# Transformer block with mixture of experts: batches written out, ones written once, VectorE's order and the residual chain's pieces changed

**Profile.** One profiled execution on the slowest core, in us unless ns is written; L12 is line 12 of the kernel. 1 busy time (PEld: TensorE's weight loads), 2 busy tenths in 40 slices (PEclk: granted clock), 3 DMA queues, 4 the chain that ended last, 5 costly groups with the idle time before them and its releaser, 6 DMA issues.

```text
span 1270.4 us, 23149 instructions
## 1 busy us (share of the span) xinstructions
PE 1095.4 (86%) x6848; PEld 664.6 (52%) x6880; DVE 868.0 (68%) x1908; ACT 588.7 (46%) x908; POOL 351.3 (28%) x572
## 2 busy tenths in 40 slices
PE   1578898999978989899997889898998798889997
PEld 0554333368765434337875533334887553333786
DVE  7678877546667877735756787774566778775565
ACT  3543554743353455572335255456334435557332
POOL 5232311133333221122423321121243323111242
PEclk9999999999988999999989899899998999999999
DMA  6373000000129000000025600000011920000002
GB/s 160 84 90 37 2 2 2 18 18 13 57 55 105 2 2 2 2 18 18 22 82 59 67 2 2 1 5 23 9 51 53 98 29 3 1 2 18 18 17 67
DMA packets 49968, 41.82 MB, mean 33 GB/s; under 512 B 9824, under 2 KB 49312, under 8 KB 49824
## 3 DMA queue, kind: packets, MB, share of 16 engines
q1 hardware_dynamic: 49824, 40.08, 18.1%
HBM read 19.74 MB, written 4.19 MB: 19 GB/s over the span
## 4 chain that ended last, share of the span: by engine, by line
PE 62%; DVE 15%; issue 13%; ACT 4%; POOL 3%; DMA 1%; SPq 1%; DVEq 0%; ACTq 0%; POOLq 0%
PE ps_main L1266 18%; PE ps_acc L1266 11%; PE ps_spare L1328 9%; PE ps_acc L1526 8%; PE ps_main L1500 6%; DVE mxa L1045 5%; PE ps_spare L1266 3%; ACT pexp L881 2%; PE ps_spare L1332 2%; PE ps_spare L1350 1%; DVE mpart L1061 1%; DVE mxb L1045 1%; POOL hd_lo L716 1%; DVE rb L1016 1%; DMA stage_w<-in_L_attn_w_dram 1%
## 5 line engine op out<-in xcount | busy, mean ns | idle before, releaser
L881 ACT ACTIVATE pexp<-ps_main 128x1024 f32<-128x1024 f32 (+3 forms) x384 | 295.8, 810 | 222.8 <-PE ps_main L1500 220.6
L1045 DVE TENSOR_REDUCE mxa<-ps_spare 128x1 f32<-128x512 f32 (+3 forms) x432 | 271.3, 664 | 49.7 <-PE ps_spare L1332 30.4
L1328 PE MATMUL ps_spare<-ks,qs 96*128 96x512 bf16 (+3 forms) x768 | 231.1, 339 | 65.1 <-DVE mxa L1045 50.6
L726 POOL TENSOR_SCALAR_AFFINE_SELECT pexp<-pexp 128x256 f32<-128x256 f32 x256 | 104.7, 413 | 450.4 <-ACT pexp L881 448.4
L1328 PEld LDWEIGHTS ps_spare<-ks,qs 96*128 96x128 bf16 x768 | 74.1, 98 | 249.6 <-DVE mxa L1045 141.2
L1500 PE MATMUL ps_main<-qs,ks 99*128 99x512 bf16 (+3 forms) x768 | 178.3, 330 | 4.0 <-ACT pexp L881 2.9
L1526 PE MATMUL ps_acc<-pexp,vt 128*32 128x512 f32 (+3 forms) x1536 | 168.2, 508 | 4.2 <-POOL pexp L726 4.1
L1045 DVE TENSOR_REDUCE mxb<-ps_spare 128x1 f32<-128x384 f32 (+3 forms) x176 | 109.7, 640 | 53.7 <-PE ps_spare L1332 51.0
L734 POOL TENSOR_TENSOR gu_lo<-sgm,gu_hi 128x512 fp32r<-128x512 f32 x64 | 83.1, 1298 | 197.3 <-ACT gu_hi L900 196.8
L900 ACT ACTIVATE gu_hi<-sgm 128x512 fp32r<-128x512 f32 x64 | 40.5, 632 | 168.0 <-DVE sgm L1247 155.7
L1332 PE MATMUL ps_spare<-causal,identb 128*128 128x128 bf16 x512 | 101.6, 225 | 0.0
(11 more groups left out here) (218 smaller groups left out, 2172.9 us busy)
## 6 DMA issues: line engine op xcount, KB each, us to landing
xr<-in_L_attn_x_dram SPq DMA_DIRECT2D x100, 128.0 KB, 2.1
qs<-qkT SPq DMA_DIRECT2D x96, 128.0 KB, 8.3
out_dram<-x SPq DMA_DIRECT2D x16, 256.0 KB, 2.4
ks<-qkT SPq DMA_DIRECT2D x48, 64.0 KB, 6.0
stage_w<-in_L_attn_w_dram SPq DMA_DIRECT2D x4, 512.0 KB, 6.4
stage_w<-in_L_attn_w_dram SPq DMA_DIRECT2D x1, 1024.0 KB, 6.6
stage_w<-in_L_ffn_gate_w_dram SPq DMA_DIRECT2D x1, 704.0 KB, 5.5
stage_w<-in_L_ffn_up_w_dram SPq DMA_DIRECT2D x1, 704.0 KB, 6.9
```

Of the source, the lines that this page charges most:

```text
L726: nc.gpsimd.affine_select(out=v, in_=v, compare_op=ALU.is_ge, fill=0.0, base=0, pattern=[[0, 2], [1, P]], channel_multiplier=-1)\
L881: nc.scalar.activation(pexp[:, n % 4, :, 0:w], ps_main[:, 2 * pr:2 * pr + 2, 0:w], ACT.Exp, scale=SCALE).then_inc(exp_done.sem, 1)
L1045: last = nc.vector.reduce_max(dst, ps_spare[:, bank_of(s), 0:nj * kn].rearrange("p (j n) -> p j n", j=nj), AX_X)
L1328: ins = nc.tensor.matmul(o, qs[0:SROWS, c, g * GH + j, (qt - c * CT) * P:(qt - c * CT + 1) * P], ks[0:SROWS, g, k0:k0 + kn], start=True, s ...
```

**Timings so far.**

- median of 3 runs: 1270.95 us (1267.92 to 1276.94)
- profiled execution: 1272.11 us, its span 1270.4 us, 23149 instructions
- busy: TensorE, VectorE, ScalarE, GpSimd: 86%, 68%, 46%, 28% of the span
- chain that ended last: PE 62%, DVE 15%, issue 13%, ACT 4%, POOL 3%
- instruction queues q8 and q14: 1.11 MB and 0.62 MB
- granted TensorE clock, 656 to 666 us (start of the third batch): 0.69
- granted TensorE clock, 666 to 676 us: 1.00
- TensorE busy, 712 to 800 us and 800 to 830 us: 80.22 of 88 us, 25.20 of 30 us
- ones for `ks` (L701, GpSimd): 4 times 3.507 us, from 94.7 to 1012.6 us

**Task.**

```
xn  = layernorm(x)
h   = rmsnorm(xn) * w;  q, k, v = h@w_q, h@w_k, h@w_v        # 16 query heads, 4 kv heads, 16 wide
q, k = rope(q), rope(k)
ao  = causal_softmax(q k^T / 4) v
x1  = xn + ao@w_o;  hm = rmsnorm(x1) * w
moe = sum over the top 2 of 8 experts of weight * (silu(hm@w1) * (hm@w3)) @ w2
g   = silu( ((silu(xn@fg * s) * (xn@fu * s)) @ fd) * s )     # 704 wide
out = x + (x1 + moe) * g
```

**Modification.** All engines' loops over batches are written out in Python, so the wait values are constants (TensorE's two versions each four times). The ones in `ks` are written in the first batch alone; so that nothing overwrites them, `gu_hi` and `gu_lo` move from `ks`'s memory into that of `pexp`. On VectorE, `part_rest(2j-2)` comes ahead of `rope(2j)`. In the plan the "turn" steps come one score step later; the residual is cut into three pieces (`resx`, `res`, `stt`), `hm` into two, and the pieces are spread over more score steps; the transposes of `hm` for the first half use one bank of `ps_acc`.

```diff
-        if kt == 1 and before:
+        if kt == 2 and before:
             plan.append(("turn", *before))
...
 BESIDE_SCORES = {
-    (0, 1, 2): [("ao", 0, 0)], (0, 1, 3): [("ao_lo", 0, 0)], (0, 1, 4): [("ao", 0, 1)], (0, 1, 5): [("ao_lo", 0, 1)],
-    (0, 1, 6): [("wo", 0, 0)], (0, 1, 7): [("res", 0, 0)],
-    (1, 1, 2): [("wo", 0, 1)], (1, 1, 3): [("res", 0, 1)], (1, 1, 5): [("r2", 0)], (1, 1, 6): [("hm", 0)],
-    (1, 1, 7): [("hmt", 0, 0)],
-    (2, 1, 0): [("hmt_lo", 0, 0)], (2, 1, 2): [("hmt", 0, 1)], (2, 1, 3): [("hmt_lo", 0, 1)], (2, 1, 5): [("lg", 0)],
-    (3, 1, 2): [("lt", 0), ("route", 0, 0)], (3, 1, 3): [("route", 0, 1)], (3, 1, 4): [("e", 0), ("route", 0, 2)],
-    (3, 1, 5): [("route", 0, 3)], (3, 1, 6): [("ct", 0), ("ct_out", 0)],
+    (0, 1, 3): [("ao", 0, 0)], (0, 1, 4): [("ao_lo", 0, 0)], (0, 1, 5): [("ao", 0, 1)], (0, 1, 6): [("ao_lo", 0, 1)],
+    (0, 1, 7): [("wo", 0, 0), ("resx", 0, 0)],
+    (1, 1, 0): [("res", 0, 0)], (1, 1, 1): [("stt", 0, 0)], (1, 1, 3): [("wo", 0, 1), ("resx", 0, 1)],
+    (1, 1, 4): [("res", 0, 1)], (1, 1, 5): [("stt", 0, 1)], (1, 1, 6): [("r2", 0)], (1, 1, 7): [("hm", 0, 0)],
+    (2, 1, 0): [("hm", 0, 1)], (2, 1, 3): [("hmt", 0, 0)], (2, 1, 4): [("hmt_lo", 0, 0)], (2, 1, 5): [("hmt", 0, 1)],
+    (2, 1, 6): [("hmt_lo", 0, 1)], (2, 1, 7): [("lg", 0)],
+    (3, 1, 3): [("lt", 0), ("route", 0, 0)], (3, 1, 4): [("route", 0, 1)], (3, 1, 5): [("e", 0), ("route", 0, 2)],
+    (3, 1, 6): [("route", 0, 3)], (3, 1, 7): [("ct", 0), ("ct_out", 0)],
 }
...
-            return ps_acc[:, {"ao": 1, "wo": 1 - n, "hmt": n, "lg": 1}[kind], :]
+            return ps_acc[:, {"ao": 1, "wo": 1 - n, "hmt": 1, "lg": 1}[kind], :]
...
-            with sp.Fori(0, B - 1) as b:
-                body(b, False)
-            body(B - 1, True)
+            for b in range(B):
+                body(b, b == B - 1)
...
-                    wait_apart(pool, out_sem.sem, out_sem.at(b, 0))
-                    wait_apart(pool, flo_done.sem, flo_done.at(b, TILES))
-                    wait_apart(pool, ra_done.sem, ra_done.at(b, TILES))
-                    nc.gpsimd.memset(ks[SROWS:SROWS + MROWS, :, :], 1.0).then_inc(ones_done.sem, 1)
+                    pool.wait_ge(flo_done.sem, flo_done.at(b, TILES))
+                    pool.wait_ge(ra_done.sem, ra_done.at(b, TILES))
+                    nc.gpsimd.memset(ks[SROWS:SROWS + MROWS, :, :], 1.0).then_inc(ones_done, 1)
...
-                    if j == TILES:
+                    if b == 0 and j == TILES:
                         ones_below_k()
...
-            with pool.Fori(0, B) as b:
+            for b in range(B):
                 body(b)
...
                     if 2 <= j <= TILES // 2 + 1:
                         part_low(2 * j - 3)
+                    if 1 <= j <= TILES // 2:
+                        part_rest(2 * j - 2)
                     if 2 * j < TILES:
                         rope(2 * j)
-                    if 1 <= j <= TILES // 2:
-                        part_rest(2 * j - 2)
...
+                def residual_x(c, u):
+
+                    i = c * CT + 2 * u
                     for n in (i, i + 1):
                         got_x(n)
                         nc.vector.tensor_scalar(x1[:, n, :], xr[:, n % 4, :], rstd[:, n:n + 1], nmr[:, n:n + 1],
                                                 ALU.mult, ALU.add).then_inc(x_used.sem, 1)
+
+                def residual(c, u):
+
+                    i = c * CT + 2 * u
                     dve.wait_ge(x_used.sem, x_used.at(b, i + 2))
                     dve.wait_ge(wo_ps.sem, wo_ps.at(b, 2 * c + u + 1))
                     v = x1[:, i:i + 2, :].rearrange("p t d -> p (t d)")
                     nc.vector.tensor_tensor(v, v, side("wo", c, u), ALU.add).then_inc(x1_done.sem, 1)
+
+                def residual_stats(c, u):
+
+                    i = c * CT + 2 * u
                     dve.wait_ge(x1_done.sem, x1_done.at(b, 2 * c + u + 1))
                     nc.vector.bn_stats(st6[:, 2 * u, :], x1[:, i, :])
                     last = nc.vector.bn_stats(st6[:, 2 * u + 1, :], x1[:, i + 1, :])
...
                             elif (g, c) == (2, 1):
-                                pe.wait_ge(hmlo_done.sem, hmlo_done.at(b, 1))
+                                pe.wait_ge(x1_done.sem, x1_done.at(b, 2))
```

More of the change, by code:

```diff
@@ L121 @@
     (0, "a"): [("last",)], (0, "b"): [("ao", 1, 0), ("ao_lo", 1, 0)],
[2 rows of a table removed]
+    (1, "b"): [("ao", 1, 1), ("ao_lo", 1, 1)], (2, "a"): [("wo", 1, 0), ("resx", 1, 0), ("res", 1, 0), ("stt", 1, 0)],
+    (2, "b"): [("wo", 1, 1), ("resx", 1, 1), ("res", 1, 1), ("stt", 1, 1)],
[1 row of a table added]
     (4, "a"): [("hmt", 1, 0), ("hmt_lo", 1, 0)], (4, "b"): [("hmt", 1, 1), ("hmt_lo", 1, 1)], (5, "b"): [("lg", 1)],
@@ L275, in shared @@
             return made
-        ((stage_w,), (qs, ks), (aoT_hi, aoT_lo, hm, x1, lgT, sgm, gu_hi, gu_lo)) = shared(
+        ((stage_w,), (qs, ks), (aoT_hi, aoT_lo, hm, x1, lgT, sgm)) = shared(
             [("stage_w", [P, SLOTS, 2048], F32)],
@@ L280, in build @@
             [("aoT_hi", [P, KD, CH], F32R), ("aoT_lo", [P, KD, CH], F32R),
-             ("hm", [P, CT, D], F32), ("x1", [P, TILES, D], F32), ("lgT", [NE, CHUNKS, CH], F32), ("sgm", [P, 2, CH], F32),
-             ("gu_hi", [P, 3, CH], F32R), ("gu_lo", [P, 3, CH], F32R)])
-        ((pexp,), (xn, sgf, hd_hi, hd_lo)) = shared(
+             ("hm", [P, CT, D], F32), ("x1", [P, TILES, D], F32), ("lgT", [NE, CHUNKS, CH], F32), ("sgm", [P, 2, CH], F32)])
+        ((pexp,), (xn, sgf, hd_hi, hd_lo), (_, gu_hi, gu_lo)) = shared(
             [("pexp", [P, 4, 2, CH], F32)],
             [("xn", [P, CT, D], F32), ("sgf", [P, 2, CH], F32),
-             ("hd_hi", [P, 2, CH], F32R), ("hd_lo", [P, 2, CH], F32R)])
+             ("hd_hi", [P, 2, CH], F32R), ("hd_lo", [P, 2, CH], F32R)],
+            [("below_gu", [P, CT, D], F32), ("gu_hi", [P, 3, CH], F32R), ("gu_lo", [P, 3, CH], F32R)])
         ((qkT,), (hmT_hi, hmT_lo)) = shared(
@@ L349, in build @@
         mpart_done = count("mpart_done", N_HALF)
-        ones_done = count("ones_done", 1)
+        ones_done = sem("ones_done")
         mrow_in = [count(f"mrow_in{n}", 16 * N_HALF // 2) for n in range(2)]
@@ L696, in ones_below_k @@
                     pool.wait_ge(w_lo_done, len(staged))
-                    pool.wait_ge(fin_done.sem, fin_done.at(b, 0))
-                    wait_apart(pool, out_sem.sem, out_sem.at(b, 0))
-                    wait_apart(pool, flo_done.sem, flo_done.at(b, TILES))
-                    wait_apart(pool, ra_done.sem, ra_done.at(b, TILES))
-                    nc.gpsimd.memset(ks[SROWS:SROWS + MROWS, :, :], 1.0).then_inc(ones_done.sem, 1)
-                    wait_apart(pool, ones_done.sem, ones_done.at(b, 1))
+                    pool.wait_ge(flo_done.sem, flo_done.at(b, TILES))
+                    pool.wait_ge(ra_done.sem, ra_done.at(b, TILES))
+                    nc.gpsimd.memset(ks[SROWS:SROWS + MROWS, :, :], 1.0).then_inc(ones_done, 1)
+                    pool.wait_ge(ones_done, 1)
                 rope(0)
@@ L901, in body @@
                     act_side(BESIDE_EXPERTS.get((n, "b"), []))
-            with act.Fori(0, B) as b:
+            for b in range(B):
                 body(b)
@@ L1181, in dve_side @@
                                 .then_inc(aolo_done.sem, 1)
+                        elif kind == "resx":
+                            residual_x(*at)
                         elif kind == "res":
                             residual(*at)
+                        elif kind == "stt":
+                            residual_stats(*at)
                         elif kind == "hm":
[L1185 to L1189, removed]
+                            c, u = at
+                            if u == 0:
+                                dve.wait_ge(r2_done.sem, r2_done.at(b, c + 1))
+                                if c:
+                                    dve.wait_ge(hmt_ps.sem, hmt_ps.at(b, c * KD))
+                            for t in (2 * u, 2 * u + 1):
                                 last = nc.vector.tensor_scalar(hm[:, t, :], x1[:, c * CT + t, :], r2[:, c, t:t + 1],
                                                                None, ALU.mult)
-                            last.then_inc(hm_done.sem, 1)
+                            if u:
+                                last.then_inc(hm_done.sem, 1)
                         elif kind == "hmt_lo":
@@ L1213, in dve_side @@
                             finish(*at)
-                def residual(c, u):
+                def residual_x(c, u):
                     i = c * CT + 2 * u
@@ L1253, in body @@
                 assert k[0] == DCHAIN, k[0]
-            with dve.Fori(0, B) as b:
+            for b in range(B):
                 body(b)
@@ L1383, in pe_side @@
                                 pe.wait_ge(hm_done.sem, hm_done.at(b, c + 1))
-                            elif c == 0:
-                                pe.wait_ge(ot_done.sem, ot_done.at(b, turn_of(2, 1)))
```

(8 more changed lines are left out.)

**Outcome.** New time over old: 0.9522, so faster.

The changed kernel takes 1210.19 us (median of 4 runs, 1209.31 to 1213.37) against 1270.66 us before (now the median of four runs): 60.5 us less, ratio 0.9522 (95% interval 0.9483 to 0.9561). Its profiled execution took 1210.49 us, the span is 1208.6 us.

The account below looks back on a forecast made before the run. TensorE and VectorE were taken to share the limit, alternating in the attention stages, with TensorE nearly full elsewhere. Terms 13 + 7 + 10 + 4 = 34 us took 1271 to 1237 us, range 1216 to 1257.

Parts of the forecast that it names:

- 2.5 us a batch for both: Attention stages: later turns and the residual chain's own steps together gain 2.5 us a batch, 10 us.
- residual chain: VectorE's chain through r2 and the norm behind it gets steps of its own; counted with the turn, 10 us together.
- the wait for ot: TensorE waits 7.8 us for the copied-out ot, which a turn one step later hides.
- the chain through r2: The chain runs through r2 and the norm behind it, which now get steps of their own.
- The batch's edge: Batch boundary: straight-line code removes 1.9 us idle and 2.5 us slow matmuls at three boundaries, 13 us.
- That unrolled code costs little more fetching: Instruction queues: 1.73 MB moved for 23,149 instructions, so the loop already refetches its body and unrolling adds little.
- The ones: GpSimd's memset coincides with a VectorE operation 3.55 us on the chain; first batch only saves three times 2.5 us, 7 us.
- Split ahead of rope: TensorE waits 26.9 us for rr; an earlier split gains 1 us a batch, 4 us, though rope is pushed back.
- The rival forecast of 1286 us: VectorE waits 2 us in four steps a batch, 32 us, rope limits, half other gains lost; slower by over 1%: 0.04.

**Why the prediction had the direction and missed the size.**

The forecast was 1237 us, 34 us less; measured were 1210.19 us, 60.5 us less, below the stated range. The direction was right, and each of the four parts paid; every one was put too small, and for two of them the place or the mechanism of the price was missed. The terms of the forecast beside what the runs give. The loops were tried by themselves on the kernel before (1271.35 us, run beside it); the other parts were taken back from the changed kernel, one at a time:

| part | foreseen | measured |
|---|---|---|
| loops over batches written out (foreseen at the batch's edge only) | 13 us | 21.7 us (1249.63 with this alone) |
| ones written once | 7 us | 11.9 us (1222.07 with them back) |
| turns later, residual and norm in short pieces | 10 us | 22.4 us (1232.62 with the old plan) |
| split ahead of rope | 4 us | 8.9 us (1219.04 with rope first) |
| sum | 34 us | 64.9 us; all together 60.5 us |

Each ratio to the kernel before is uncertain by some 0.4 to 0.6%, mostly by that kernel's own spread; the runs of each changed kernel lie within about 6 us of one another, so the parts of 9 and 12 us are known to a few us. The move of `gu_hi` and `gu_lo` to other memory was taken back in no run.

**The main cause.** The time came back because TensorE stands idle less between dependent pieces of work: 134.4 us instead of 175.0 us, 40.6 us less. The idle stretches cost twice, once themselves, and again because the granted clock is at half for a while behind some of them: over the same 6848 matmuls TensorE was busy 1074.2 us instead of 1095.4 us, 21.2 us less. The two are the 61.8 us by which the span is shorter. The mean granted clock rose from 0.972 to 0.993, which over the span is 35.6 us short of full speed before and 8.5 us after; the difference, 27 us, is an upper bound of the clock's share, since TensorE was partly idle in those stretches. No part of the change alone gives it; the largest are the loops written out (21.7 us) and the short pieces of the residual and norm (18.1 us come back when only they are put together again, at their new places).

**The term that was most mis-sized** was "2.5 us a batch for both", later turns and residual chain: 22.4 us for four batches, 5.6 each. The prediction looked for the price in the wait for ot (7.8 us) and in the chain through r2. The first was near in size: with the turn alone put back 8.7 us came back. The failed step was the residual chain, for which that left some 2 us: with the residual and norm alone in one piece the kernel took 1228.31 us, 18.1 more (the two overlap by some 4 us). Its price was not in the chain through r2 but between the row maxima: a residual in one piece keeps VectorE from them for 2.15 us; both PSUM banks stay full, TensorE waits 1.5 to 1.7 us, and behind that the granted clock falls (0.70 over 4 us behind the first residual, 0.50 behind the second). With the residual in one piece, TensorE was busy 27.6 us in the stage of the second half's group 1 against 23.4 us for the same work in three pieces, and the stage took 31.8 instead of 25.6 us. The prediction reckoned the clock's price at the batch's edge and nowhere else; in the kernel before the granted clock was 0.90 in this stage too.

**The batch's edge** (1.9 us idle and 2.5 us of slow matmuls at each of three) was right: both are gone with the loops written out alone. In that kernel the stage with the edge is shorter by 2.1 to 2.2 us, three times, and the projections behind an edge by 1.8 to 2.4 us: 13 us together. The failed step was that writing the loops out acts only there. Another 1.1 to 2.3 us a batch came from the stage of the maxima, up to 0.3 us from most attention stages, and 0.9 us from the first batch's projections. The queue instructions that work out wait values are gone as well (18,920 instructions instead of 23,149), and "issue" on the chain fell from 13% to 10% by the loops alone. Which share of this rest is their time, and which the clock, no run here separates. The Trainium skill ("Advanced Engine Details and Errata", section "Control Flow Timing") gives about 51 ns for a branch and about 108 ns for a compare-and-branch; here TensorE stood idle 1.94 us at the loop's edge, many times either figure, and the measurement decides.

**That unrolled code costs little more fetching** held, and more than that: the instruction queues moved 1.23 MB instead of 1.73 MB.

**The ones**: foreseen three times 2.5 us. With the memset back in every batch, it held up a VectorE cast by 3.2 us in the second and third batch, and the stage of the maxima took 5.4 and 4.2 us more there (with a further 1.5 us at a fallen clock in the next stage of the third). In the fourth batch it cost nothing, since the cast had begun 0.08 us ahead of the memset. Some of the 11.9 us is not the memset's: 1.3 us lies in the first batch, which has the memset in both kernels. With the clock at 1.00 the same hold-up cost 3.2 us with the loops written out alone, so 2.5 us was near the price of the wait alone and left out the clock's. (The memset starts at 706.15 us in the trace before, not at 706.6.)

**Split ahead of rope**: 1 us a batch foreseen, 2.2 us measured. In the projections' stage, where the order was changed, it was 1.1 to 1.5 us a batch, 4.8 us in all, so the forecast was near there; the other 4 us lie in later stages, most of them in group 1 of the second half, and what carries them there stays open. TensorE's waits for rr are 11.8 us with the split first and 26.9 us with rope first. The rival forecast of 1286 us rested on VectorE waiting some 2 us a step and rope being late; it did not come true: the projections' stage is 20.2 us with the split first and 21.3 us with rope first.

**To carry to other kernels.**

Where two engines pass a small number of banks to and fro, put nothing between two turns of the exchange that is longer than the slack of the banks: the same residual and norm operations cost 18 us less over the kernel in pieces with maxima between them. Price an idle stretch of TensorE with the granted clock of the microseconds behind it, in every stage, not only where the idle is plain to see. Take constant data out of the batch loop also when its engine has time to spare, for what it blocks may be on another engine's path.

**What the runs showed of the hardware.**

- A cast of 128x16 elements on VectorE, 0.20 us by itself, takes 3.35 to 3.55 us when it starts while GpSimd writes its 3.5 us memset; started 0.08 us ahead of the memset it takes 0.21 us. A tensor_tensor, reductions from PSUM and a scalar_tensor_tensor beside the same memset kept their 0.23, 0.68 and 0.75 us. The Trainium skill ("SBUF — State Buffer", section "Who interferes with whom") says that a cast can use both of VectorE's ports and then contends for the pair shared with GpSimd, whoever issues first holding it for the whole instruction, while tensor_reduce never contends. The trace agrees for the cast in both orders and for the reductions.
- The same stream of instructions meets the clock differently from batch to batch: with the loops alone written out, the second half's group 1 took 31.2 to 31.3 us in three batches and 34.7 us in the third, where the granted clock over the 4 us from 788 us was 0.50 (windows of that kernel):

```profile
788.00:792.00 4.00, 4.00 (x22) 1.76 (x20) 2.45 (x5) 1.62 (x2) 0.00 (x0) 0.50 0.02 4
...
805.00:812.00 7.00, 6.92 (x25) 2.15 (x25) 3.67 (x6) 2.05 (x2) 0.81 (x2) 0.52 0.00 0
```

- The edge of a loop that every engine runs cost TensorE 1.94 us of idle time with no wait to show for it; written out, the next matmul starts 0.12 us after the one before.
